# Layer 0 attention: the keys' remainder behind the two sums of key tiles on GpSimd

## The chip, the cores and the metric

The kernel runs on one core of a Trainium2 chip. The metric is the device time of one execution in microseconds (us). The engines are PE (TensorE), DVE (VectorE), ACT (ScalarE), POOL (GpSimd) and SP (SyncE, which here issues all transfers). Each engine works through its own program in order. They meet through semaphores.

## The reference, cut to what matters

The kernel computes four layers of attention and feed-forward with layer norms between them. The change touches only the attention of layer 0, on 4 sequences of 512 tokens of width 128, with 16 query heads and 4 key heads of 64:

```python
q = (x @ Wq).reshape(B, L, H, DH)
k = (x @ Wk).reshape(B, L, KV, DH)
v = (x @ Wv).reshape(B, L, KV, DH)
q = q * cos + _rotate_half(q) * sin
k = k * cos + _rotate_half(k) * sin
qg = q.reshape(B, L, KV, G, DH)
attn = jnp.einsum('bqkgd,bskd->bkgqs', qg, k) * scale
attn = jax.nn.softmax(attn, axis=-1)
out = jnp.einsum('bkgqs,bskd->bqkgd', attn, v).reshape(B, L, H * DH)
return out @ Wo
```

## The kernel before

The function is `attention64`. The work is cut into pairs of query heads: 8 pairs `p` in each of 4 sequences `b`, 32 pairs in all. They are numbered here 0 to 31, number 8b + p. Each engine does one turn for each pair (`pe_unit`, `dve_unit`, `act_unit`, `pool_unit`, `sp_unit`). The first 4 turns and the last 4 are unrolled and the 24 between are a loop of three rounds of eight. In a turn other pairs' preparation is done as well. In the turn of pair u:

- PE runs eight steps, s = 0 to 7. Each step makes one score tile of pair u (`pe_e`, L2138 with the keys rounded to a short format, L2139 with the remainder) in one of two banks. Between them it makes the scores for the row maxima of pair u+2 (L2030), the value products (L2150), at step 2 the sum products of pair u-1 (L2160, from GpSimd's totals) and at steps 6 and 7 the next queries and keys (L2022, L2024).
- ACT takes the exponential of each score tile (L2229). Behind step 2 it casts the queries of pair u+3 (`act_q_high`, L2085) and copies the sums of pair u-1 out of their bank (`act_sum`, L2244). Step 4's scores on PE wait for that copy, since they go into the bank it empties.
- DVE takes the row maxima (L2052), multiplies new queries and keys by cos and sin into `q_t`, `k_t` (L2048, L2049), inverts the sums (L2196, L2198) and norms the output into `o_n` (L2205).
- POOL makes what is left of the queries of pair u+3 behind ACT's cast (`pool_q_low`, L2095, named q_low below), adds up three of the four key tiles of pair u's probabilities in two steps (`pool_total`, L2268 twice), and adds the rotated queries of pair u+4 (`pool_rope`, L2075, `q_f`; for keys L2078, `k_f`). Where pair u+3 is the first of its key head, it also makes `k_rest` (`pool_k_low`, L2123), the keys less the rounded keys.
- SP issues the transfers in a fixed order: spread of the inverses (L2311), maxima (L2281), sums (L2295, L2300), cast queries (L2102), values (L2275), inverses (L2305), `k_rest` into `k_lo` (`sp_place_keys`, L2109), and at the end the swap of neighbouring rows that the rotation of pair u+4's queries and keys wants (`sp_swap`, L2289).

Two query pairs share one key head, so keys are prepared for even pairs only. Their rounding and remainder (L2115, L2123, L2109) stand in the turns of the odd pairs 1, 3 to 27, and `k_f` in those of the even ones. For pairs 0 and 2 all of it lies ahead of the first turn, in code of its own.

PE uses the keys of pair u+3 three turns later. `sp_place_keys` waits for `k_rest`:

```python
wait_keys(sp, k_low, unit, 1)
for h in range(2):
    sp.dma_start(k_lo[kv][half[h], h, :].bitcast(F32), k_rest[half[h], :].bitcast(F32)).then_inc(k_placed[kv], 16)
```

Of the kernel before, what the change touches and what calls it, by code (L numbers as in the profile page):

```python
# [1847 lines left out]
def attention64(env):  # L1848
# [11 lines left out]
    with Stage(env, "l0a") as st:  # L1860
        yT = st.sb("yT", [P, FULL])
        with Stage(env, "l0a_core") as sc:
# [99 lines left out]
            def at(b, p, k=0):  # L1962

                return b + (p + k) // PAIRS, (p + k) % PAIRS

            def number(unit):
                return PAIRS * unit[0] + unit[1]

            def is_real(unit):
                return not isinstance(unit[0], int) or 0 <= unit[0] < BATCH  # L1970

            def keyed(unit):
                return unit[1] % PAIRS_PER_KV == 0
# [21 lines left out]
            def numbered(b, p):  # L1995
                n, _ = first_use(b, p)
                return [((n + i, b), use) for i, use in enumerate(uses(b, p))]
# [9 lines left out]
            def wait_unit(eng, sem, unit, per, extra):  # L2007

                if is_real(unit):
                    eng.wait_ge(sem, per * number(unit) + extra)  # L2010

            def wait_keys(eng, sem, unit, per):

                if is_real(unit):
                    eng.wait_ge(sem, per * (A_KV * unit[0] + unit[1] // PAIRS_PER_KV + 1))
# [49 lines left out]
            def pool_rope(pool, unit, listed, what):  # L2065

                b, p = unit
                pool.wait_ge(taken, count(use_of(listed, what, 0)) + SHARED)
                if what == "q":
                    wait_unit(pool, q_swapped, unit, 32, 32)  # L2070
                else:
                    wait_keys(pool, k_swapped, unit, 32)
                if what == "q":
                    wait_unit(pool, q_low, at(b, p, -2), 2, 2)
                    nc.gpsimd.tensor_tensor(q_f[p % 2][:, :], q_t[0][:, :], q_t[1][:, :], ALU.add).then_inc(q_added, 1)  # L2075
                else:
                    wait_keys(pool, k_low, at(b, p, -PAIRS_PER_KV), 1)
                    nc.gpsimd.tensor_tensor(k_f[:, :], k_t[0][:, :], k_t[1][:, :], ALU.add).then_inc(k_added, 1)  # L2078
# [8 lines left out]
            def pool_q_low(pool, unit):  # L2087
                b, p = unit
                wait_unit(pool, q_added, unit, 1, 1)
                if keyed(unit):  # L2090
                    wait_keys(pool, k_added, unit, 1)
                wait_unit(pool, q_high, unit, 2, 2)
                split = q_split[p % Q_SLOTS]
                for h in range(2):
                    nc.gpsimd.tensor_tensor(split[rest[h], h, :], q_f[p % 2][half[h], :], split[half[h], h, :], ALU.subtract).then_inc(q_low, 1)  # L2095
                wait_unit(pool, q_low, unit, 2, 2)
# [20 lines left out]
            def pool_k_low(pool, unit):  # L2117
                kv = unit[1] // PAIRS_PER_KV
                wait_keys(pool, k_high, unit, 1)
                last = at(*unit, -PAIRS_PER_KV)  # L2120
                if is_real(last):
                    pool.wait_ge(k_placed[last[1] // PAIRS_PER_KV], 32 * (last[0] + 1))
                nc.gpsimd.tensor_tensor(k_rest[:, :], k_f[:, :], k_hi[kv][:, :], ALU.subtract).then_inc(k_low, 1)  # L2123
# [126 lines left out]
            def pool_unit(pool, b, p):  # L2250
                rope, early = at(b, p, 3), at(b, p, Q_SLOTS)
                if is_real(rope):
                    pool_q_low(pool, rope)
                    if keyed(rope):
                        pool_k_low(pool, rope)
                wait_unit(pool, s_ready, at(b, p, -2), 1, 1)
                pool_total(pool, (b, p), 1)
                pool_total(pool, (b, p), 2)
                if is_real(early):
                    for what in "qk" if keyed(early) else "q":  # L2260
                        pool_rope(pool, early, numbered(b, p), what)

            def pool_total(pool, unit, kt):
                u, i = number(unit), unit[1] % 2
                pool.wait_ge(exp_done, A_STEPS * u + 2 * (kt + 1))
                if kt > 1:
                    pool.wait_ge(pool_step, u + kt - 1)
                add = nc.gpsimd.tensor_tensor(total[i][:, :, :], total[i][:, :, :] if kt > 1 else probs[i][:, 0, :, :], probs[i][:, kt, :, :], ALU.add)  # L2268
                add.then_inc(summed if kt == TPS - 2 else pool_step, 1)
# [76 lines left out]
            with nc.Block() as block:  # L2346
# [51 lines left out]
                @block.gpsimd  # L2398
                def _(pool):
                    for p in range(Q_SLOTS):  # L2400
                        listed = [(n, use) for n, use in numbered_before if use[1] == (0, p)]
                        for what in "qk" if keyed((0, p)) else "q":
                            pool_rope(pool, (0, p), listed, what)
                        if p < 3:
                            pool_q_low(pool, (0, p))
                        if keyed((0, p)):
                            pool_k_low(pool, (0, p))
                    run(pool, pool_unit)
# [520 lines left out]
```

## Time and profile before

| what | us |
|---|---|
| median of 3 runs | 2263.65 (2262.01 to 2267.40) |
| the profiled execution, its own time | 2263.89 |
| its span in the trace | 2262.2 |
| PE busy over the span | 1779.3 |
| DVE busy | 1562.8 |
| ACT busy | 1009.5 |
| POOL busy | 805.7 |

The turns of the attention of layer 0 take from about 66 to 515 us of the span. In the trace, "idle before" is the time for which an engine stood in front of an instruction, and the name behind the arrow is what released it. SP's rows are issues of transfers: their duration is that of issuing, not of the transfer.

### The profile page before, as it was taken

What the parts mean: (1) busy time and instruction counts of PE and PEld (TensorE: products, weight loads), DVE (VectorE), ACT (ScalarE), POOL (GpSimd) and SP (SyncE); (2) the same over time, 40 slices, a digit from 0 to 9 for tenths busy, and PEclk for the clock granted to TensorE, in tenths of its full rate; (3) what the DMA queues carried; (4) which work ended last, traced back from release to release, by engine and by line L of the source; (5) the groups of instructions that cost most, each with busy time, mean ns of one, the idle gap of its engine ahead of it and who ended that gap; (6) DMA issues with size and microseconds to landing.
All of it is one profiled execution on the core that took longest, in us unless ns stands there. A gap on an engine that the chain in (4) does not pass through costs nothing. (4 is left out here: it accounts for less than half of the span.)

```text
span 2262.2 us, 30540 instructions
## 1 busy us (share of the span) xinstructions
PE 1779.3 (79%) x9076; PEld 873.2 (39%) x9090; DVE 1562.8 (69%) x3641; ACT 1009.5 (45%) x1979; POOL 805.7 (36%) x691
## 2 busy tenths in 40 slices
PE   3999999982747996599979748987667888749996
PEld 1444444431522334223354322335312233437774
DVE  3655555534467863599936757863668999779998
ACT  1444454441423670258921014660355666235552
POOL 3666777742031221300010131220016666434443
PEclk8899999995877996789979877996867999759998
DMA  3233333321032100511000051100010000010000
GB/s 110 74 81 81 81 81 81 81 46 33 1 98 69 45 23 14 173 34 43 25 2 1 0 163 30 44 23 5 17 44 12 0 0 0 25 71 0 0 0 19
DMA packets 117259, 97.91 MB, mean 43 GB/s; under 512 B 50866, under 2 KB 95412, under 8 KB 116500
## 3 DMA queue, kind: packets, MB, share of 16 engines
q1 hardware_dynamic: 117140, 96.44, 14.9%
q8 instruction: 60, 0.98, 0.2%
q14 instruction: 59, 0.48, 0.1%
HBM read 45.14 MB, written 20.32 MB: 29 GB/s over the span
## 5 line engine op out<-in xcount | busy, mean ns | idle before, releaser
L2229 ACT ACTIVATE l0a_core_probs<-bank 128x512 f32<-128x512 f32 x256 | 152.3, 597 | 181.4 <-PE bank L2139 178.9
L2052 DVE TENSOR_REDUCE l0a_core_rowmax<-bank 128x1 f32<-128x512 f32 x256 | 168.0, 684 | 93.3 <-PE bank L2030 93.0
L538 PE MATMUL bank<-stg_k_st,stg_q_st 48*128 48x512 bf16 (+3 forms) x768 | 172.3, 349 | 53.0 <-PEq L266 48.0
L1503 POOL TENSOR_TENSOR l3scan_hc<-l3scan_state,l3scan_c_sb 128x512 f32<-128x512 f32 x128 | 162.2, 1270 | 82.1 <-DVE l3scan_state L1485 72.9
L554 PE MATMUL bank<-stg_q_st,stg_k_st 64*128 64x512 bf16 (+3 forms) x768 | 166.5, 335 | 25.1 <-ACT l1a_core_probs L610 8.0
L1443 PE MATMUL bank<-l3scan_hc,ident 128*128 128x512 f32 x256 | 153.1, 689 | 30.1 <-DVE l3m_zs L1495 21.0
L591 DVE TENSOR_REDUCE l1f_core_rowmax<-bank 128x1 f32<-128x512 f32 x256 | 154.3, 670 | 9.8 <-PE bank L538 9.8
L610 ACT ACTIVATE l1f_core_probs<-bank 128x512 f32<-128x512 f32 x256 | 137.9, 602 | 44.2 <-PE bank L554 41.1
L1485 DVE TENSOR_TENSOR_SCAN l3scan_state<-l3scan_decay,bank 128x512 f32<-128x512 f32 x128 | 154.1, 1209 | 1.5 <-ACT l3scan_decay L1465 1.5
L2030 PE MATMUL bank<-l0a_core_k_hi,l0a_core_q_split 128*128 128x512 f32 x256 | 138.7, 550 | 17.1 <-DVE l0a_core_q_t L2049 15.7
L1765 POOL TENSOR_TENSOR l3e_hid_lo<-l3e_hid,l3e_hid_hi 128x512 fp32r<-128x512 f32 x72 | 100.9, 1401 | 136.4 <-DVE l3e_hid_hi L1756 136.4
L588 DVE CUSTOM_DVE_ANT_0 bank<-bank,l2a_v_mask 128x512 f32<-128x512 f32 (+3 forms) x256 | 116.9, 518 | 25.8 <-PE bank L538 25.8
L1745 ACT ACTIVATE l3e_hid<-bank,l3f_b 128x512 f32<-128x512 f32 x144 | 92.2, 686 | 92.2 <-PE bank L1714 51.5
L588 DVE CUSTOM_DVE_ANT_0 bank<-bank,l1a_v_mask 128x512 f32<-128x512 f32 (+3 forms) x256 | 116.8, 517 | 21.8 <-PE bank L538 21.8
L610 ACT ACTIVATE l2a_core_probs<-bank 128x512 f32<-128x512 f32 (+3 forms) x256 | 95.6, 453 | 66.3 <-PE bank L554 66.1
L2150 PE MATMUL bank<-l0a_core_probs,l0a_core_v_st 128*64 128x512 f32 x512 | 124.0, 605 | 0.0
L610 ACT ACTIVATE l1a_core_probs<-bank 128x512 f32<-128x512 f32 (+3 forms) x256 | 95.5, 454 | 61.9 <-PE bank L554 61.4
L554 PEld LDWEIGHTS bank<-stg_q_st,stg_k_st 64*128 64x128 bf16 x768 | 48.8, 93 | 188.6 <-ACT l1f_core_probs L610 53.6
L1759 DVE TENSOR_TENSOR l3e_hid_lo<-l3e_hid,l3e_hid_hi 128x512 fp32r<-128x512 f32 x72 | 117.7, 1634 | 2.5
L2138 PE MATMUL bank<-l0a_core_q_split,l0a_core_k_hi 128*128 128x512 f32 x256 | 105.9, 414 | 9.7 <-ACT l0a_core_sums L2244 7.8
L1464 ACT COPY l3scan_c_sb<-bank 128x512 f32<-128x512 f32 x128 | 74.9, 585 | 77.9 <-POOL l3scan_hc L1503 55.9
L220 ACT COPY x_feat<-bank 128x512 f32<-128x512 f32 x32 | 18.7, 585 | 194.9 <-PE bank L215 194.9
(498 smaller groups left out, 4128.4 us busy)
## 6 DMA issues: line engine op xcount, KB each, us to landing
l0a_core_q_t<-l0a_core_q_t SPq DMA_DIRECT2D x64, 128.0 KB, 2.0
l0a_core_q_max<-l0a_core_q_split SPq DMA_DIRECT2D x64, 128.0 KB, 2.3
l0a_core_inv<-l0a_core_inv_scr SPq DMA_DIRECT2D x64, 128.0 KB
l3g_w<-in_l3f_w SPq DMA_DIRECT2D x18, 256.0 KB, 5.8
l0a_core_k_t<-l0a_core_k_t SPq DMA_DIRECT2D x32, 128.0 KB, 2.0
l0a_core_k_lo<-l0a_core_k_rest SPq DMA_DIRECT2D x32, 128.0 KB, 2.3
stg_q_st<-l1a_q_scr SPq DMA_DIRECT2D x32, 96.0 KB, 2.5
stg_k_st<-l1a_k_scr SPq DMA_DIRECT2D x32, 96.0 KB, 2.5
```

What stands on the lines that cost most here:

```text
L538: nc.tensor.matmul(bank_of["m", n][:, 0:keys_to(qt)], q_st[g][half(r), j, qt * P:(qt + 1) * P], k_st[g][half(r), j, 0:keys_to(qt)], start= ...
L554: nc.tensor.matmul(bank_of["e", n][:, q_from(kt):SEQ], k_st[g][with_max(r), j, kt * P:(kt + 1) * P], q_st[g][with_max(r), j, q_from(kt):SE ...
L588: nc.vector.tensor_tensor_reduce(out=src, in0=src, in1=mask[:, SEQ - keys_to(qt):SEQ], scale=1.0, scalar=-3.0e38, op0=ALU.add, op1=ALU.max ...
L591: nc.vector.tensor_reduce(out, src, AX.X, ALU.max).then_inc(max_done, 1)
L610: nc.scalar.activation(probs[:, kt, h, q_from(kt):SEQ], bank_of["e", n][:, q_from(kt):SEQ], ACT.Exp, scale=scale).then_inc(exp_done, 1)
L1443: nc.tensor.matmul(y_bank[:, :], env.ident[:, :], hc[n % HC_RING][:, :], start=n == 0, stop=n == NS - 1).then_inc(y_done, 1)
L1485: nc.vector.tensor_tensor_scan(state[n % RING][:, :], decay[n % RING][:, :], drive[n % RING][:, :], 0.0, ALU.mult, ALU.add).then_inc(scann ...
L1503: nc.gpsimd.tensor_tensor(hc[n % HC_RING][:, :], state[n % RING][:, :], c_sb[n % RING][:, :], ALU.mult).then_inc(hc_done, 1)
L2030: mm = nc.tensor.matmul(out[:, :], q_split[p % Q_SLOTS][:, h, qt * P:(qt + 1) * P], k_hi[kv][:, :], start=True, stop=True)
L2052: ins = nc.vector.tensor_reduce(rowmax[p % 2][:, s:s + 1], src[:, :], AX.X, ALU.max)
L2150: mm = nc.tensor.matmul(o_bank[p % 2][half[h], :], v_st[kv][:, kt, :], probs[p % 2][:, kt, h, :], start=kt == 0, stop=kt == TPS - 1)
L2229: nc.scalar.activation(probs[p % 2][:, kt, h, :], e_bank[(p + s + (s >= SUM_AT)) % 2][:, :], ACT.Exp, scale=scale).then_inc(exp_done, 1)
```

## The change

In `pool_unit`, the call of `pool_k_low` moves from in front of the two calls of `pool_total` to behind them:

```diff
                 if is_real(rope):
                     pool_q_low(pool, rope)
-                    if keyed(rope):
-                        pool_k_low(pool, rope)
                 wait_unit(pool, s_ready, at(b, p, -2), 1, 1)
                 pool_total(pool, (b, p), 1)
                 pool_total(pool, (b, p), 2)
+                if is_real(rope) and keyed(rope):
+                    pool_k_low(pool, rope)
                 if is_real(early):
```

The condition is the same. On the other engines nothing moves. On POOL, one turn of an odd pair in the loop, from q_low to the next `q_f` (an ISA or REGISTER_ALU row is bookkeeping for a wait). Before:

```order
 L2095 TENSOR_TENSOR l0a_core_q_split<-l0a_core_q_f,l0a_core_q_split 64x512 x2
 L2122 REGISTER_ALU
 L2123 TENSOR_TENSOR l0a_core_k_rest<-l0a_core_k_f,l0a_core_k_hi 128x512
 L2265 ISA
 L2268 TENSOR_TENSOR l0a_core_total<-l0a_core_probs 128x1024
 L2265 REGISTER_ALU
 L2268 TENSOR_TENSOR l0a_core_total<-l0a_core_total,l0a_core_probs 128x1024
 L2068 REGISTER_ALU
 L2010 ISA
 L2075 TENSOR_TENSOR l0a_core_q_f<-l0a_core_q_t 128x512
```

and now:

```order
 L2095 TENSOR_TENSOR l0a_core_q_split<-l0a_core_q_f,l0a_core_q_split 64x512 x2
 L2265 ISA
 L2268 TENSOR_TENSOR l0a_core_total<-l0a_core_probs 128x1024
 L2265 REGISTER_ALU
 L2268 TENSOR_TENSOR l0a_core_total<-l0a_core_total,l0a_core_probs 128x1024
 L2122 REGISTER_ALU
 L2123 TENSOR_TENSOR l0a_core_k_rest<-l0a_core_k_f,l0a_core_k_hi 128x512
 L2068 REGISTER_ALU
 L2010 ISA
 L2075 TENSOR_TENSOR l0a_core_q_f<-l0a_core_q_t 128x512
```

`k_rest` has moved from in front of the first total to behind the second. On SP, whose order is the same in both kernels, the rows of the same turn from the cast queries to the spread that opens the next turn:

```order
L2102 DMA l0a_core_q_max<-l0a_core_q_split 64x512 x2
L2010 ISA
L2275 ISA
L2275 DMA l0a_core_v_st<-l0a_core_v_all 128x4x64
L2305 DMA l0a_core_inv_scr<-l0a_core_packed_inv 128x2x4
L2015 REGISTER_ALU
L2109 DMA l0a_core_k_lo<-l0a_core_k_rest 64x512 x2
L2286 REGISTER_ALU
L2289 DMA l0a_core_q_t<-l0a_core_q_t 64x512 x2
L2311 DMA l0a_core_inv<-l0a_core_inv_scr 64x512 x2
```

The transfer of `k_rest`, L2109, stands in front of the swap, L2289, and of the spread, L2311; none of them has moved.

## Rows read from the trace of the kernel before

**Rows 1.** Stretches: length, PE, PEld, DVE, ACT, POOL busy us; PEclk, DMA share, GB/s

```profile
57.00:113.00 56.00, 52.28 (x187) 25.66 (x188) 35.22 (x63) 23.44 (x41) 34.27 (x22) 0.87 0.27 73
...
136.00:164.00 28.00, 24.93 (x102) 11.38 (x103) 14.29 (x28) 12.41 (x21) 19.51 (x12) 1.00 0.30 73
...
274.00:302.00 28.00, 27.32 (x111) 12.58 (x109) 16.38 (x32) 13.98 (x24) 20.06 (x13) 1.00 0.31 81
```

**Rows 2.** Waits from 70 to 515 us: total us, times, longest us

```profile
POOL l0a_core_q_f L2075 <- DMA l0a_core_q_t<-l0a_core_q_t: 66.5, 24, 4.6
ACT l0a_core_q_split L2085 <- POOL l0a_core_q_f L2075: 37.3, 28, 3.2
...
PEld bank L2138 <- ACT l0a_core_sums L2244: 15.7, 18, 2.2
```

**Rows 3.** Timeline of ACT, then PE, then PE's weight loads, pair 16

```profile
294.33 1.26 ACT L2085 CAST l0a_core_q_split<-l0a_core_q_f 64x512 fp32r<-64x512 f32 x2 [1.64 <-POOL l0a_core_q_f L2075]
295.62 0.59 ACT L2244 COPY l0a_core_sums<-bank 128x512 f32<-128x512 f32 x1
...
293.86 0.62 PE L2160 MATMUL bank<-l0a_core_total,l0a_core_ones 128*32 128x512 f32 x1
...
296.25 0.19 PEld L2138 LDWEIGHTS bank<-l0a_core_q_split,l0a_core_k_hi 128*128 128x128 f32 x1 [0.64 <-ACT l0a_core_sums L2244]
```

**Rows 4.** Timeline of POOL, pair 15 and the start of 16

```profile
281.84 2.63 POOL L2095 TENSOR_TENSOR l0a_core_q_split<-l0a_core_q_f,l0a_core_q_split 64x512 fp32r<-64x512 f32 x2 [0.23 <-POOL l0a_core_k_f L2078]
284.63 1.28 POOL L2123 TENSOR_TENSOR l0a_core_k_rest<-l0a_core_k_f,l0a_core_k_hi 128x512 fp32r<-128x512 f32 x1 [0.17 <-POOL l0a_core_q_split L2095]
285.88 2.36 POOL L2268 TENSOR_TENSOR l0a_core_total<-l0a_core_probs 128x1024 f32<-128x1024 f32 x1
288.38 2.38 POOL L2268 TENSOR_TENSOR l0a_core_total<-l0a_core_total,l0a_core_probs 128x1024 f32<-128x1024 f32 x1
293.04 1.26 POOL L2075 TENSOR_TENSOR l0a_core_q_f<-l0a_core_q_t 128x512 f32<-128x512 f32 x1 [2.27 <-DMA l0a_core_q_t<-l0a_core_q_t]
```

**Rows 5.** Timeline of ACT, pair 15, steps 3 and 5

```profile
282.54 0.60 ACT L2229 ACTIVATE l0a_core_probs<-bank 128x512 f32<-128x512 f32 x1 [0.21 <-PE bank L2139]
...
285.27 0.60 ACT L2229 ACTIVATE l0a_core_probs<-bank 128x512 f32<-128x512 f32 x1 [1.00 <-PE bank L2139]
```

**Rows 6.** Timeline of SP, pair 15: start, duration of issuing

```profile
289.09 1.11 SPq L2109 DMA_DIRECT2D l0a_core_k_lo<-l0a_core_k_rest  x2
290.31 1.17 SPq L2289 DMA_DIRECT2D l0a_core_q_t<-l0a_core_q_t  x2
```

**Rows 7.** Waits of SP's queue from 60 to 515 us

```profile
SPq L2109 <- POOL l0a_core_k_rest L2123: 3.0, 1, 3.0
```

**Rows 8.** Timelines of POOL and SP, pairs 1, 5, 9 and 27

```profile
90.59 2.38 POOL L2268 TENSOR_TENSOR l0a_core_total<-l0a_core_total,l0a_core_probs 128x1024 f32<-128x1024 f32 x1
...
90.60 1.13 SPq L2109 DMA_DIRECT2D l0a_core_k_lo<-l0a_core_k_rest  x2
...
145.74 2.39 POOL L2268 TENSOR_TENSOR l0a_core_total<-l0a_core_total,l0a_core_probs 128x1024 f32<-128x1024 f32 x1
152.69 1.28 POOL L2075 TENSOR_TENSOR l0a_core_q_f<-l0a_core_q_t 128x512 f32<-128x512 f32 x1 [4.56 <-DMA l0a_core_q_t<-l0a_core_q_t]
...
147.46 1.12 SPq L2109 DMA_DIRECT2D l0a_core_k_lo<-l0a_core_k_rest  x2
148.70 2.47 SPq L2289 DMA_DIRECT2D l0a_core_q_t<-l0a_core_q_t  x2
...
205.64 1.69 SPq L2289 DMA_DIRECT2D l0a_core_q_t<-l0a_core_q_t  x2
...
209.95 1.28 POOL L2075 TENSOR_TENSOR l0a_core_q_f<-l0a_core_q_t 128x512 f32<-128x512 f32 x1 [3.35 <-DMA l0a_core_q_t<-l0a_core_q_t]
...
453.97 2.38 POOL L2268 TENSOR_TENSOR l0a_core_total<-l0a_core_total,l0a_core_probs 128x1024 f32<-128x1024 f32 x1
...
454.72 1.11 SPq L2109 DMA_DIRECT2D l0a_core_k_lo<-l0a_core_k_rest  x2
```

## The prediction

> **What bounds the kernel now.** The table of stretches comes first [rows 1]. In the attention of layer 0, TensorE is busy 27.32 of 28 us in a stretch of the steady part, at a granted clock of 1.00. No other engine comes near that. GpSimd is busy 20.06 of 28, so it has spare time, and its own sum of work is not the limit. What a reader must look for is therefore the short pauses of TensorE, and the queue that each pause hangs on.
>
> The waits say which [rows 2]. Over the whole stage TensorE's weight loads at L2138 stand 15.7 us in 18 pieces until ScalarE has copied the sums (L2244). ScalarE's casts of the queries (L2085) stand 37.3 us in 28 pieces behind GpSimd's sum `q_f` (L2075), and `q_f` stands 66.5 us in 24 pieces behind the transfers into `q_t`. So there is one chain: swap of `q_t` on SP, `q_f` on GpSimd, the casts and then the sums copy on ScalarE, and TensorE's scores at step 4. The sums copy sits right behind the casts in ScalarE's program and the scores need the bank that it empties.
>
> The chain is read in one even pair, pair 16. ScalarE idles 1.64 us until `q_f` is there, casts from 294.33, and copies the sums from 295.62 with no pause in between; TensorE's sum product had begun at 293.86, 1.76 us before that copy [rows 3]. The scores start at 296.25, with 0.64 us of idle time in the weight load behind that copy [rows 3]. From the swap to the scores, nothing is slack: what makes that swap later makes TensorE later by as much.
>
> **The change part by part.** No instruction is added and none removed. In each turn that rounds keys, `k_rest` (one L2123) trades places with the two totals (two L2268). That happens in the 14 odd pairs 1, 3 to 27. The keys made ahead of the first turn stay as they are.
>
> *The totals come earlier.* They start where `k_rest` started. In pair 15 the second total ended at 288.38 + 2.38 = 290.76 and would end about 1.25 us sooner. TensorE's sum product that reads it started at 293.86 [rows 3, 4], 3.1 us after the end. What decides that start is the eight products L2150 in front, so the earlier total is worth nothing. The first total needs the exponentials of steps 0 to 3, the second those to step 5. Step 3 starts at 282.54 and step 5 at 285.27, 0.60 us each, so they end at 283.14 and 285.87 [rows 5]. The totals would start at about 284.63 and 287.1 [rows 4]. Neither waits.
>
> *`k_rest` comes later.* GpSimd's work from the remainder to the second total is the same in another order, so `k_rest` ends no sooner than the second total did, 290.76. A pause of about 0.1 to 0.2 us at the two new neighbourhoods is possible (the 0.17 and 0.23 in front of like instructions), so 290.96 is the other end [rows 4]. GpSimd itself is not held up by this: `q_f` came at 293.04 and waited 2.27 us for its transfer [rows 4].
>
> *Who waits for `k_rest`.* TensorE needs these keys three pairs later, some 40 us on, so it does not. But SP does: L2109, the transfers of `k_rest` into `k_lo`, wait for it, and SP works through its program in order. Before, `k_rest` ended at 284.63 + 1.28 = 285.91 and SP came to L2109 only at 289.09 [rows 4, 6]. Over the stage SP stood for `k_rest` only once, 3.0 us, in one place [rows 7]. Now SP stands at L2109 from 289.0 to 290.76 or 290.96. Behind L2109 in SP's queue are the swap of the next queries, L2289, and then L2311. So the swap moves by 290.76 - 289.09 = 1.67 us at the least and 1.87 at the most in this pair; I take 1.8. That is the swap on which the chain above begins. It took 293.04 - 290.31 = 2.73 us from its first issue to `q_f`, and it is neither quicker nor slower when it starts later [rows 4, 6]. L2311 moves too, but its reader `o_n` feeds only L2168, which stands behind the delayed scores anyway.
>
> *Does the next turn give it back?* No. The next two swaps are behind TensorE's products of the same turn, which follow the delayed scores, and the next `k_f`, `q_low`, totals and `k_rest` follow those swaps. The loop of two pairs now closes over GpSimd and SP. In the steady part two pairs took 27.6 us (L2109 at 289.09 in pair 15 and at 454.72 in pair 27, six periods [rows 6, 8]), and they will take about 29.4.
>
> *The sum.* The same difference, end of the second total minus start of L2109, was taken in all 14 odd pairs. Pair 1: 92.97 - 90.60 = 2.37. Pair 5: 148.13 - 147.46 = 0.67. Pair 27: 456.35 - 454.72 = 1.63 [rows 8]. The five pairs 1 to 9 add up to 9.3 us and the nine pairs 11 to 27 to 15.0 us (1.59 to 1.85 each): 24.3 us with no new pause on GpSimd, and 14 x 0.2 = 2.8 us more with the longest, 27.1. I take 0.13 a pair, 26.1. Two early swaps landed slowly: in pair 5 from 148.70 to 152.69, 3.99 us, against the steady 2.73, and in pair 9 from 205.64 to 209.95, 4.31 us [rows 8]: 2.9 us more than usual in the two. At another moment they may land normally, and I take half of this off, which leaves about 25 us. The bounds are 24.3 - 2.9 = 21.4 and 27.1.
>
> [...]
>
> Against the profiled execution of 2263.89 us, which is 0.24 us from the median of 2263.65, the forecast is 2263.9 + 25 = **2289 us**, its own range 2285 to 2291.
>
> **The rivals.**
>
> *The earlier totals pay.* If TensorE's sum products really started on the second total, each of the 14 odd pairs would gain up to 1.25 us, 17.5 us in all, and the time would be 2246. Against it stands the 3.1 us between the total's end and the product's start; it would decide only where that gap were under 1.25 us.
>
> *The later swap is hidden.* SP stands, but the swap still lands before ScalarE reaches the casts: 2264, no change. It needs 1.7 us of slack in the chain. ScalarE's own wait of 1.64 us for `q_f` speaks against it, for it says that the swap is late already. A half of it, with some 0.8 us a pair absorbed by work that TensorE can do meanwhile, would give about 2277. TensorE takes its work in order, so I see no such work.
>
> *The clock falls.* TensorE's pause at the scores grows from 0.64 to about 2.4 us. Before, such a pause was up to 2.2 us long [rows 2], and a stretch in which TensorE was busy only 24.93 of 28 us was still granted 1.00 [rows 1]. So it should stay at the upper level, 2.4 GHz. If it fell to 1.2 GHz now and then, so that a stretch of 56 us were granted 0.87 as that at the start of the stage [rows 1], each such stretch would lose 13%, 7.3 us; with one or two, 2296 to 2304. The Trainium skill ("TensorE: Matmul & The Clock Gate", HAM oscillation) says that pauses of TensorE send its clock down and make the products after them slow; the trace does not agree for pauses as long as these.
>
> *The change does nothing.* The order of the program shows `k_rest` behind both totals in the unrolled turns and in the loop, so only the waits could undo it, and there are none that do.
>
> **How the numbers follow.** Forecast 2285 to 2291: 0.75. Half absorbed, 2272 to 2284: 0.09. Hidden: 0.05. Earlier totals pay: 0.03. Clock falls or further waits, above 2292: 0.08. A measurement of this kernel tells about 0.2% from no change, 4.5 us. Slower is the first, second and last together, 0.92; same 0.05; faster 0.03. The range of 8 in 10 is 2281 to 2296, which takes in the bounds, part of the half-absorbed case and one slow stretch.
>
> **What would show it.** Right: SP's L2109 waits for `k_rest` in 14 places, about 1.7 us each; `q_f` in even pairs 1.8 us later behind the second total; ScalarE's pause in front of L2085 about 3.4 us there; TensorE's wait for L2244 about 2.4; the two-pair period 29.4 us. The 14 transfers start right behind `k_rest`. Wrong: a period of 27.6 us with the same waits, or TensorE idle at another line, or a granted clock under 1.00 between 113 and 467 us.

## The result and the profile after

The changed kernel takes 2303.74 us (median of 4 runs, 2300.73 to 2306.89), the kernel before 2263.40 beside it. The ratio is 1.0175, with a 95% interval of 1.0156 to 1.0195. That is 40 us slower where 25 were forecast, and above the range of 2281 to 2296.

All of it lies in the turns of layer 0's attention. From the first sums copy (L2244) to the last the kernel before took 428.3 us (83.92 to 512.20) and the changed one 467.8 us (84.70 to 552.50), 39.5 us more.

SP's waits and the waits of the other engines from 70 us to the end of the turns (total us, times, longest us), after:

```profile
SPq L2109 <- POOL l0a_core_k_rest L2123: 29.8, 15, 3.0
```

```profile
POOL l0a_core_q_f L2075 <- DMA l0a_core_q_t<-l0a_core_q_t: 94.8, 24, 4.5
ACT l0a_core_q_split L2085 <- POOL l0a_core_q_f L2075: 61.6, 28, 5.0
PEld bank L2138 <- ACT l0a_core_sums L2244: 40.0, 18, 4.1
```

These answer to [rows 7] and [rows 2]. SP stood 3.0 us for `k_rest` before, once, and now 29.8 us: 26.8 us more, 1.9 in each of 14 turns. Further along the chain the waits have grown by 28.3, 24.3 and 24.3 us. The same chain, with the same links, has become longer by about what was forecast, 25 us. It does not make up 40.

The chain in one odd turn and the next even one, turns 15 and 16 of the changed kernel, on POOL, SP and ACT (with the sums copies of turns 14 and 18):

```profile
304.05 2.37 POOL L2268 TENSOR_TENSOR l0a_core_total<-l0a_core_probs 128x1024 f32<-128x1024 f32 x1 [0.17 <-POOL l0a_core_q_split L2095]
306.57 2.38 POOL L2268 TENSOR_TENSOR l0a_core_total<-l0a_core_total,l0a_core_probs 128x1024 f32<-128x1024 f32 x1
308.90 1.29 POOL L2123 TENSOR_TENSOR l0a_core_k_rest<-l0a_core_k_f,l0a_core_k_hi 128x512 fp32r<-128x512 f32 x1
314.18 1.29 POOL L2075 TENSOR_TENSOR l0a_core_q_f<-l0a_core_q_t 128x512 f32<-128x512 f32 x1 [3.99 <-DMA l0a_core_q_t<-l0a_core_q_t]
```

```profile
308.01 0.37 SPq L2305 DMA_DIRECT2D l0a_core_inv_scr<-l0a_core_packed_inv  x1
310.22 1.11 SPq L2109 DMA_DIRECT2D l0a_core_k_lo<-l0a_core_k_rest  x2
311.44 1.18 SPq L2289 DMA_DIRECT2D l0a_core_q_t<-l0a_core_q_t  x2
```

```profile
287.46 0.59 ACT L2244 COPY l0a_core_sums<-bank 128x512 f32<-128x512 f32 x1
...
315.51 1.25 ACT L2085 CAST l0a_core_q_split<-l0a_core_q_f 64x512 fp32r<-64x512 f32 x2 [3.41 <-POOL l0a_core_q_f L2075]
316.79 0.59 ACT L2244 COPY l0a_core_sums<-bank 128x512 f32<-128x512 f32 x1
...
347.64 0.59 ACT L2244 COPY l0a_core_sums<-bank 128x512 f32<-128x512 f32 x1
```

In the kernel before, SP had gone from L2305 to L2109 [rows 6] with 0.12 us between:

```profile
288.60 0.37 SPq L2305 DMA_DIRECT2D l0a_core_inv_scr<-l0a_core_packed_inv  x1
```

Now `k_rest` ends at 310.19 and SP goes on at 310.22. The swap begins at 311.44 and `q_f` 2.74 us behind it. ScalarE stood 3.41 us for it where it stood 1.64 [rows 3], and two pairs take 316.79 - 287.46 = 29.33 us. Up to here everything is as forecast. But the next two pairs take 347.64 - 316.79 = 30.85 us, and no wait in the chain explains the 1.5 us. PE shows it, in turn 14 (with which the period of 29.33 begins) and in turn 16 (with which that of 30.85 begins):

```profile
288.10 0.50 PE L2138 MATMUL bank<-l0a_core_q_split,l0a_core_k_hi 128*128 128x512 f32 x1 [2.00 <-ACT l0a_core_sums L2244]
...
289.76 0.40 PE L2138 MATMUL bank<-l0a_core_q_split,l0a_core_k_hi 128*128 128x512 f32 x1
...
290.32 1.94 PE L2150 MATMUL bank<-l0a_core_probs,l0a_core_v_st 128*64 128x512 f32 x8
292.19 0.50 PE L2030 MATMUL bank<-l0a_core_k_hi,l0a_core_q_split 128*128 128x512 f32 x1
...
317.43 0.50 PE L2138 MATMUL bank<-l0a_core_q_split,l0a_core_k_hi 128*128 128x512 f32 x1 [1.98 <-ACT l0a_core_sums L2244]
...
319.66 0.63 PE L2138 MATMUL bank<-l0a_core_q_split,l0a_core_k_hi 128*128 128x512 f32 x1
...
320.65 2.52 PE L2150 MATMUL bank<-l0a_core_probs,l0a_core_v_st 128*64 128x512 f32 x8
323.10 0.50 PE L2030 MATMUL bank<-l0a_core_k_hi,l0a_core_q_split 128*128 128x512 f32 x1
```

After the pause in turn 14 the products take their usual 0.40 us and the eight value products 1.94. After the pause in turn 16, which is no longer, they take 0.63 and 2.52. From the first score behind the pause to the maxima product L2030 at the end of this work 4.09 us go by in turn 14 and 5.67 in turn 16: this is the 1.6 us. The granted clock in stretches of 15 us (length, PE busy and instructions, PEclk, DMA share, GB/s) agrees:

```profile
270.00:285.00 15.00, 14.46 (x67) 1.00 0.34 82
285.00:300.00 15.00, 12.95 (x51) 1.00 0.25 71
300.00:315.00 15.00, 14.60 (x67) 1.00 0.35 89
315.00:330.00 15.00, 12.95 (x42) 0.89 0.22 57
```

In the stretch from 315 us the clock was at its lower level, 1.2 GHz, for a part of the time. From 75 to 525 us 11 of 30 such stretches are under 1.00. In the kernel before the whole of 80 to 500 us was granted 1.00.

The periods of two pairs, from the starts of the sums copies in even turns:

```
turns          2-4   4-6   6-8   8-10  10-12 12-14 14-16 16-18 18-20 20-22 22-24 24-26 26-28 28-30 30-32
before        28.04 30.08 27.56 29.70 27.76 27.74 27.58 27.56 27.65 27.60 27.59 27.60 27.57 24.01 27.00
after         33.05 32.18 29.33 30.64 30.47 31.09 29.33 30.85 30.97 31.04 30.96 30.91 29.27 25.63 26.08
half filler   30.61 30.66 30.20 29.65 29.33 29.45 29.32 29.29 29.38 29.48 29.31 29.29 30.88 25.73 26.98
```

(The third line belongs to an experiment below.) From turn 14 to turn 28 two kinds of period stand side by side: those of 29.3 us, 1.7 more than before, and those of 30.9, another 1.6.

### The profile page after: what moved, and what is told of

Read it like the earlier page. It is cut to its first block and busy times, and to the rows that moved or that the text cites. A ratio compares the mean times of both kernels' runs of the same rounds, so it can differ in the third digit from the quotient of the medians.

```text
span 2300.7 us, 30561 instructions
## 1 busy us (share of the span) xinstructions
PE 1796.2 (78%) x9090; PEld 880.6 (38%) x9090; DVE 1563.0 (68%) x3641; ACT 1009.7 (44%) x1979; POOL 807.2 (35%) x691
## 5 line engine op out<-in xcount | busy, mean ns | idle before, releaser
L2030 PE MATMUL bank<-l0a_core_k_hi,l0a_core_q_split 128*128 128x512 f32 x256 | 144.1, 572 | 17.2 <-DVE l0a_core_q_t L2049 15.7
L2138 PE MATMUL bank<-l0a_core_q_split,l0a_core_k_hi 128*128 128x512 f32 x256 | 108.8, 425 | 33.9 <-ACT l0a_core_sums L2244 32.1
L2139 PE MATMUL bank<-l0a_core_q_max,l0a_core_k_lo 128*128 128x512 f32 x256 | 104.2, 407 | 0.0
```

Of the source, the lines that this page charges most:

```text
L2030: mm = nc.tensor.matmul(out[:, :], q_split[p % Q_SLOTS][:, h, qt * P:(qt + 1) * P], k_hi[kv][:, :], start=True, stop=True)
```

## The experiments

Each ran beside the kernel before on the same chip; the time of that is given with it.

**The swap ahead of the keys' transfer.**

```diff
                 if is_real(last):
                     sp_store(sp, last)
-                if is_real(rope) and keyed(rope):
-                    sp_place_keys(sp, rope)
                 if is_real(early):
                     for what in "qk" if keyed(early) else "q":
                         sp_swap(sp, early, numbered(b, p), what)
+                if is_real(rope) and keyed(rope):
+                    sp_place_keys(sp, rope)
```

> The changed kernel, with SP's program turned at one place: the swap of the next queries (L2289) stands ahead of the transfers of the keys' remainder (L2109). The remainder is made as late as in the changed kernel. Theory (the loss starts in SP's queue, where the swap stands behind a transfer that waits): the loss is gone, 2259 to 2266 us, two pairs take 27.6 us, the granted clock is 1.00 in the stage. Rival (the loss comes from GpSimd's own order or from late keys): over 2285 us as the remainder is no earlier.

2270.93 us against 2264.07, ratio 1.0018 (1.0000 to 1.0036). GpSimd's order is that of the changed kernel, and 33 of the 40 us are gone by turning two rows in SP's program. Now that the swap is issued first, the remainder is ready when SP comes to it (SP's wait at L2109 is 4.0 us in all, 3.0 of them the old one). Not all is gone: the steady periods are 28.0 us (one is 28.6), not 27.6, and the stage 5.7 us longer than before. The norm on VectorE and the product behind it show where (timelines of DVE and PE):

```profile
299.38 0.69 DVE L2205 TENSOR_TENSOR l0a_core_o_n<-bank,l0a_core_inv 128x512 f32<-128x512 f32 x1 [0.23 <-DMA l0a_core_inv<-l0a_core_inv_scr]
```

```profile
300.12 1.12 PE L2168 MATMUL bank<-l0a_core_o_n,l0a_core_wo 128*128 128x512 f32 x2 [0.29 <-DVE l0a_core_o_n L2205]
```

L2311, the spread of the inverses, has still got the keys' transfer in front of it, and its reader now stands 20.3 us in 19 pieces for it, where it stood 13.4 in 4 before.

**Swap and spread both ahead of it.**

```diff
+                early_spread = p % 2 == 0 and is_real(at(b, p, 2))
-                if is_real(last) and is_real(at(b, p, -2)):
+                if is_real(last) and is_real(at(b, p, -2)) and not early_spread:
                     sp_spread(sp, at(b, p, -2))
...
                 if is_real(rope) and keyed(rope):
+                    if is_real(last):
+                        sp_spread(sp, last)
                     sp_place_keys(sp, rope)
```

(the block with `sp_place_keys` standing behind the swap, as above)

> The changed kernel, with both transfers that stood behind the keys' remainder in SP's program taken ahead of it in the turns concerned: the swap (L2289) and the spread of the inverses (L2311). With the swap alone ahead, two pairs took 27.98 us and the norm on VectorE waited for the spread. Theory (all of the loss is what stands behind the waiting transfer in SP's queue): two pairs take 27.6 us or less, the time is that of the kernel before, 2261 to 2267 us. Rival (the rest of the loss, 5.7 us in the stage, comes from GpSimd's order): 2268 to 2272 us.

2261.59 us against 2264.29, ratio 0.9991 (0.9977 to 1.0006). The stage takes 426.6 us and the steady periods 27.5 to 27.7. With nothing behind the waiting transfer that anyone is in a hurry for, the late remainder costs nothing that can be measured. No run has SP's new order with GpSimd's old one and nothing else changed, so a small gain from SP's order that hides a small cost on GpSimd is not excluded.

**The remainder between the totals.**

```diff
                 pool_total(pool, (b, p), 1)
-                pool_total(pool, (b, p), 2)
                 if is_real(rope) and keyed(rope):
                     pool_k_low(pool, rope)
+                pool_total(pool, (b, p), 2)
```

> The remainder stands between the two totals. It should end 1.25 + 1.25 us later than in the kernel before (about 288.4 us in pair 15) and thereby still ahead of the time at which SP comes to it (289.09). Theory (only the part of the delay that goes past SP's arrival costs): no loss, 2261 to 2267 us, except for up to 1 us a pair in the first pairs. Rival (each microsecond by which the remainder is later costs): half of the loss, about 2283 us.

2267.48 us against 2264.07, ratio 1.0010 (0.9994 to 1.0027). The stage takes 428.9 us, 0.6 more than before. SP's wait for `k_rest` is the old one, as SP's waits show:

```profile
SPq L2109 <- POOL l0a_core_k_rest L2123: 3.0, 1, 3.0
```

The remainder is later by half of what it is later in the changed kernel, and this half is free. Only what goes past SP's arrival costs.

**The same with a useless subtraction ahead of the remainder.** `pad` is a buffer of its own.

```diff
                 pool_total(pool, (b, p), 1)
                 if is_real(rope) and keyed(rope):
+                    pool_pad(pool, rope)
                     pool_k_low(pool, rope)
                 pool_total(pool, (b, p), 2)
...
+            def pool_pad(pool, unit):
+                wait_keys(pool, k_high, unit, 1)
+                nc.gpsimd.tensor_tensor(pad[:, :], k_f[:, :], k_hi[unit[1] // PAIRS_PER_KV][:, :].bitcast(F32), ALU.subtract)
```

> As the one with the remainder between the totals, with one more subtraction of 128x512 (1.27 us, its result unused) in front of the remainder, so that it ends 1.2 us sooner than in the changed kernel, and SP waits about 0.6 us in the steady pairs. Theory (late swap): 14 pairs lose 0.6 us, the first ones about 1.1: 9 us. The pause of TensorE is then about 1.2 us. If the clock stays at 1.00 after such a pause, 2270 to 2275 us. If the clock falls here too, some 14 us more, 2286 us.

2271.22 us against 2264.07, ratio 1.0021 (1.0003 to 1.0040), so 7 us. SP waits a little (the lines are shifted by the added function, `k_rest` is L2128 here):

```profile
SPq L2110 <- POOL l0a_core_k_rest L2128: 11.3, 15, 3.0
```

That is 8.3 us more than before in 14 turns. The steady periods are 28.0 to 28.2 us at a clock of 1.00. In the profiled execution, which took 2278.29 us, the stage was 12.1 us longer than before: the clock fell once there (0.89 from 210 to 225 us, behind a pause of 1.87), after a swap that took 3.67 us to reach `q_f`. The median of 7 us need not hold such a fall.

**The same subtraction in the changed kernel.**

```diff
                 pool_total(pool, (b, p), 2)
                 if is_real(rope) and keyed(rope):
+                    pool_pad(pool, rope)
                     pool_k_low(pool, rope)
```

> The changed kernel, with one more subtraction of 128x512 (1.27 us, its result unused) in front of the remainder: SP waits for it 1.3 us longer in each of 14 turns. Theory of two losses: two pairs take 30.6 us where the clock stays and 32.1 to 32.6 us where it falls; with a fall in about as many periods as in the changed kernel 2320 to 2324 us, with a fall in all 14 up to 2332 us. Rival (TensorE's pause is capped because some other chain takes over): under 2312 us.

2320.04 us against 2264.29, ratio 1.0261 (1.0230 to 1.0291), at the low edge of what was expected. SP's wait is 46.3 us, 16.5 more than in the changed kernel; the time has grown by 56 instead of 40. The periods are of two kinds here too from turn 14 on, 30.5 and 32.0 to 32.1, with one of 33.4. TensorE's pauses in even turns are 2.96 to 3.32 us there. Behind that of 3.21 us in turn 20 a product takes 0.63 us, behind that of 3.16 in turn 24 0.39. By this the clock fell in 4 of the 8 even turns from 14 to 28, and in the changed kernel, with pauses of 2.0 us, in 6. So a longer pause did not bring more falls.

The wait added at L2109 and the time added go together like this: none and nothing that can be measured with the remainder between the totals, 8.3 and 7 us with the subtraction there, 26.8 and 40 in the changed kernel, 43.3 and 56 with the subtraction in it. The first two match. The last two have 13 us more time than wait, and it is in these two kernels that the second kind of period recurs.

**A filler in TensorE's pause.** The scores of step 3 are made several times over in even pairs; each time overwrites the last, and only the last is announced.

```diff
-                nc.tensor.matmul(out[:, :], k_hi[kv][:, keys], q_split[slot][:, h, :], start=True, stop=False)
-                nc.tensor.matmul(out[:, :], k_lo[kv][:, h, keys], q_max[slot][:, h, :],
-                                 start=False, stop=True).then_inc(e_ready, 1)
+                for i in range(5 if s == SUM_AT and p % 2 == 0 and is_real(at(b, p, -1)) else 1):
+                    nc.tensor.matmul(out[:, :], k_hi[kv][:, keys], q_split[slot][:, h, :], start=True, stop=False)
+                    mm = nc.tensor.matmul(out[:, :], k_lo[kv][:, h, keys], q_max[slot][:, h, :], start=False, stop=True)
+                mm.then_inc(e_ready, 1)
```

> The changed kernel, but in every even pair but pair 0 TensorE makes the scores of step 3 five times instead of once (four times to no use, 1.84 us of products), in the pause in which it waits for the sums copy of ScalarE. Theory of two losses (late swap 1.8 us a period of two pairs, 29.3 us; and after the pause of 2.0 to 2.4 us the granted clock falls, another 1.5 us in most periods): the pause is filled, the clock stays at 1.00, all periods are 29.3 us and the time is 2288 to 2293 us. Rival (the periods of 30.9 us come from the late spread of the inverses or the late norm on VectorE): no gain, 2303 us or more, with periods of 30.9 us at a clock of 1.00 or as before.

2295.15 us (2290.06 to 2298.10) against 2264.07, ratio 1.0120 (1.0079 to 1.0160): 8.6 us less than the changed kernel, though TensorE does more, and 2 us above what was expected. Of the 30 stretches from 75 to 525 us 2 are under 1.00 instead of 11. The steady periods are 29.3 to 29.5 us but for one of 30.8 at the end, in which a swap took 4.22 us to reach `q_f` instead of 2.7. In turn 30, where no late swap makes a pause, the period is 1.6 us longer than in the kernel before; this is the filler itself.

**Half of the filler**, `range(3 ...` for `range(5 ...`.

> The changed kernel with half of the filler: the scores of step 3 are made three times in every even pair but pair 0 (twice to no use, 0.92 us of products), so that about 1.1 us of TensorE's pause remain. Theory (the second loss is the clock, which falls after the long pause of 2.0 us): with the shorter pause the clock stays in most periods, two pairs take 29.3 us, 2288 to 2296 us. Rival (the filler itself, not the length of the pause, took the second loss away, or the clock falls after any pause): 2299 us or more, periods of 30.9 us.

2286.21 us (2284.87 to 2288.80) against 2262.54, ratio 1.0108 (1.0086 to 1.0129), a little below what was expected. The third line of the table above is this kernel: from turn 10 to turn 26 every period is 29.3 to 29.5 us. The stretches:

```profile
270.00:285.00 15.00, 13.65 (x57) 6.69 (x57) 7.56 (x14) 6.51 (x11) 9.32 (x6) 1.00 0.35 86
285.00:300.00 15.00, 14.73 (x60) 6.99 (x59) 8.82 (x17) 7.12 (x12) 10.94 (x8) 1.00 0.27 74
300.00:315.00 15.00, 13.76 (x59) 6.78 (x58) 7.49 (x15) 6.51 (x11) 9.28 (x7) 1.00 0.35 86
315.00:330.00 15.00, 14.74 (x60) 6.84 (x58) 9.37 (x19) 7.51 (x13) 11.09 (x7) 1.00 0.26 72
```

(columns as in [rows 1]). The pause that is left to TensorE is 0.97 to 1.19 us in turns 12 to 26, the swap is as late as in the changed kernel (SP stands 30.3 us at L2109), and the clock is at 1.00 in 29 of 30 stretches. So this kernel has the first loss nearly alone, 23.7 us by the medians. The second loss is the clock, and it is what the changed kernel has on top.

The exception is at the end. The swap of turn 27, issued at 480.37, reached `q_f` only at 484.68, in 4.31 us where the changed kernel took 2.67. So TensorE paused for 2.79 us in turn 28 in spite of the filler, and there the clock fell (0.63 us a product). The late landing made the period of turns 26 to 28 1.6 us longer, and the fall did about the same to the next. The stage is 455.6 us, 27.3 more than before; without these two it would be about 24 more.

**The filler where there is no long pause**, in the kernel with swap and spread ahead of the keys' transfer.

> The full filler (the scores of step 3 five times, four to no use, 1.84 us of products) in the kernel in which the swap and the spread stand ahead of the keys' transfer, where TensorE pauses 0.6 us or less at that place. Theory (in the changed kernel the filler cost nothing as it lay in a pause of 2.0 us): here 1.2 us or more of it are not covered in each of 15 even pairs, and it costs 18 to 28 us: 2279 to 2290 us. Rival (the filler is free or a gain wherever it stands): 2268 us or less.

2280.85 us (2274.16 to 2284.13) against 2262.54, ratio 1.0085 (1.0063 to 1.0108). The periods grow from 27.6 to 28.9 us. The pauses there were too short to cover the filler, and it is no gain in itself.

**The sums copied ahead of the casts.**

```diff
-                    if s == 2 and is_real(rope):
-                        act_q_high(act, rope)
                     if s == SUM_AT - 1 and is_real(at(b, p, -1)):
                         act_sum(act, at(b, p, -1))
+                    if s == 2 and is_real(rope):
+                        act_q_high(act, rope)
```

> The changed kernel, but ScalarE copies the sums (L2244) ahead of its casts of the queries (L2085) instead of behind them. The swap is as late as in the changed kernel. Theory (the late swap reaches TensorE through the sums copy that stands behind the casts in ScalarE's program): the scores of step 4, the output product and one maxima product, about 1.1 us, go ahead in the pause, and the rest of the pause, about 0.9 us, stands in front of step 5, whose bank waits for the exponential behind the casts. Two pairs take about 28.3 us, the clock stays at 1.00, the time is 2268 to 2278 us. Rival (the swap reaches TensorE by another way): no gain, 2300 us or more.

2315.65 us against 2264.29, ratio 1.0240 (1.0212 to 1.0268): some 12 us slower than the changed kernel, where 26 to 36 us less was expected. TensorE hardly waits for the sums copy any more (0.9 us in all in the weight loads), but for the norm, as its timeline and SP's and DVE's waits say:

```profile
321.39 2.08 PE L2168 MATMUL bank<-l0a_core_o_n,l0a_core_wo 128*128 128x512 f32 x2 [3.04 <-DVE l0a_core_o_n L2205]
323.69 0.63 PE L2138 MATMUL bank<-l0a_core_q_split,l0a_core_k_hi 128*128 128x512 f32 x1
```

```profile
SPq L2109 <- POOL l0a_core_k_rest L2123: 51.5, 15, 4.2
```

```profile
DVE l0a_core_o_n L2205 <- DMA l0a_core_inv<-l0a_core_inv_scr: 43.7, 18, 5.4
```

The casts are later in the odd turns too, since the sums copy there waits for TensorE; so the remainders of queries and keys are later, and SP stands 51.5 us instead of 29.8. The spread, behind the same wait, then holds up TensorE through the norm, with the same fall of the clock behind the pause (0.63 us a product). So the sums copy is one of two ways from SP's wait to TensorE, and opening it alone moved the loss to the other.

**A try at a kernel faster than both.** It has the order of the kernel before on GpSimd, swap and spread ahead of the keys' transfer, and ScalarE's casts behind step 4. The last is (the edit to SP's program is that shown above):

```diff
-                    if s == 2 and is_real(rope):
-                        act_q_high(act, rope)
                     if s == SUM_AT - 1 and is_real(at(b, p, -1)):
                         act_sum(act, at(b, p, -1))
...
-                    if s == 3 and is_real(rope) and keyed(rope):
+                    if s == 4 and is_real(rope):
+                        act_q_high(act, rope)
+                    if s == 4 and is_real(rope) and keyed(rope):
                         act_k_high(act, rope)
```

> An attempt at a kernel better than both: the kernel before, with the swap and the spread ahead of the keys' transfer in SP's program, and with ScalarE's casts of the queries (and of the keys) behind step 4 instead of steps 2 and 3. Theory: TensorE no longer waits for the sums copy in even pairs (0.64 us in the weight load), so two pairs take about 27.1 us and the time is 2254 to 2261 us. Rival (GpSimd's remainder of the queries, totals and the next swaps become late instead): no gain or a loss, 2264 us or more.

2268.72 us against 2264.29, ratio 1.0023 (1.0006 to 1.0040): no gain, where 2254 to 2261 was expected. The steady periods are 27.8 to 28.0 us, and GpSimd's remainder of the queries now waits 102.8 us in total for the casts, where it waited 26.8 before. None of these kernels is faster than the kernel before by more than the noise.

## Why the prediction was wrong

- *What bounds the stage*: right. In the steady part TensorE's only long pause is at step 4 in even turns, behind the sums copy, and it grew to 2.0 us (2.4 in the weight load, as forecast).
- *The totals earlier are worth nothing*: right. In the changed kernel the second total of turn 15 ended at 306.57 + 2.38 = 308.95, and TensorE's sum product came 4.8 us later:

```profile
313.72 0.59 PE L2160 MATMUL bank<-l0a_core_total,l0a_core_ones 128*32 128x512 f32 x1
```

- *The swap is late by 1.67 to 1.87 us*: right in place and nearly in size. From the end of L2305's issue to L2109 SP took 0.12 us before and 1.84 in turn 15 after, so 1.72 more. Over the 14 turns SP waited 26.8 us more, against 24.3 to 27.1 in the forecast, with 26.1 taken. This is not from new pauses on GpSimd: in turn 15 from the start of the first of the three instructions to the end of the last 6.1 us go by as before (304.05 to 310.19, 284.63 to 290.76). The early turns add it, as in turn 5, where SP waited 2.1 us more and 0.67 was reckoned.
- *Two slow landings may become normal*: right, but too small. In turns 5 and 9 `q_f` now came 2.70 and 3.03 us after the swap instead of 3.99 and 4.31, which gave back 2.6 us; half of 2.9 had been taken off. That a swap can land slowly at another place is shown by turn 27 of the half filler.
- *Nothing gives the late swaps back*: right. The periods with a full clock are 1.7 us longer. Of SP's 26.8 us the two landings leave 24, and the half filler's stage, without its late landing and its one fall of the clock, lost about as much. 25 were forecast.
- *L2311 has a reader that stands behind the delayed scores*: right for this kernel, where those scores are later still. It does not hold once they are not: with the swap alone moved it cost 5.7 us in the stage, and in the kernel with the sums first it became the bound.
- *The clock stays at the upper level*: wrong, and this is the step that failed. The forecast put this term at nothing, and it was 12 to 15 us. The reason given was that pauses of up to 2.2 us and a stretch busy 24.93 of 28 us [rows 1, 2] had been granted 1.00. Both were single cases of the early turns, and 2.2 us is an idle time of the weight load; the pause of the products in that place was shorter than any that the change then made in the even turns from 14 to 28, 1.89 to 2.06 us:

```profile
213.18 0.50 PE L2138 MATMUL bank<-l0a_core_q_split,l0a_core_k_hi 128*128 128x512 f32 x1 [1.81 <-ACT l0a_core_sums L2244]
```

The change made such a pause in every even turn, and the clock fell after most of them: in six of the seven even turns from 16 to 28 by the periods of 30.9 and of 25.63 us, at 1.6 us each, and before that in turns 2, 4 and 12. The stage grew by 39.5 us. Without the 24 of the late swaps that leaves 15. The half filler's stage is 12 us shorter (467.8 against 455.6), with its late landing and its fall in it. The medians are 17.5 us apart, but by the two profiled executions 5 of these lie outside the stage, which the change does not touch.

The rival of a falling clock was named, and its 2296 to 2304 us has the result at the upper end. That is partly luck, as it counted one or two stretches of 56 us at 0.87, and what came were nine falls, most of 1.6 us. Its chance, a part of 0.08, was far too small.

The Trainium skill ("TensorE: Matmul & The Clock Gate", HAM oscillation) says that pauses of TensorE bring its clock down, which the prediction set aside; the example there is a kernel that waits 3 to 5 us for each transfer. The measurement agrees with it, and for shorter pauses: 0.63 us a product after the pause of 1.98 us. It is not each pause, as the one of 2.00 us in turn 14 shows, so one row with a pause and a full clock says little. Why one pause brought the clock down and its like did not stays open.

## What to carry to other kernels

Before a step is made later, look at who waits for it in a queue that works in order. The price was not that of the step's own reader but of what stood behind the waiting transfer, and it began where the step ended after the queue's arrival. If a forecast makes a bound TensorE pause where it did not, price the lower clock behind the pause as well; that single pauses in the trace before went unpunished is no ground to leave it out. Transfers that nobody is in a hurry for belong behind those that someone waits for.

## What was not expected of the hardware

Useless products made the changed kernel quicker. With four more products in each even turn, 0.92 us of them, it took 2286 us instead of 2304 (12 us of it in the stage), as TensorE's pause became shorter and the clock stayed at 2.4 GHz in 29 of 30 stretches instead of 19. And pauses alike to 0.02 us (2.00 and 1.98) left the clock up once and brought it down the next time, so the loss came in some periods and not in others of the same shape.
